# Graph block on one core: which edge blocks of the max aggregation are gathered, where its runs are turned, where the weighing stands, and gathers that leave out empty slots

### What is the reference?

```python
# second graph layer (node = layernorm(x), 625 x 256; bases are 128 wide)
bases = node @ W_bases
comb = node @ W_comb + b_comb
msg = bases[src]
agg_sym = segment_sum(msg * sym_w[:, None], dst, n)
agg_sum = segment_sum(msg, dst, n)
agg_max = segment_max(msg, dst, n)
aggregated = stack([agg_sym, agg_sum, agg_max], axis=1).reshape(n, 12, 32)
h = einsum('nhk,nkf->nhf', comb.reshape(n, 8, 12), aggregated).reshape(n, D) + conv_bias
# experts: 8 with hidden 1024 in the first layer, 64 with hidden 512 in the second
topk_logits, topk_idx = top_k(xf @ Wr + br, 2)
gates = softmax(topk_logits, axis=1)
for e in range(64):
    y = relu(xf @ W1[e] + b1[e]) @ W2[e] + b2[e]
    out = out + combine[:, e:e + 1] * y
```

### What was edited?

Of 41 blocks, 17 instead of 15 are formed by one-hot products, two of every five and blocks 36 and 40; 24 instead of 26 are gathered. One-hot tiles are built and source lists loaded at every fifth block. The eight weighings stand at blocks 6, 8, 11, 18, 22, 26, 30 and 34, before at 23, 25, ... 37. TensorE turns the runs of block b-2 ahead of the messages of block b, before behind them. From the third block of the first expert stage and the fifth of the second, the gathers take the list of the scatters, `goes`, in which empty slots point beyond the table, with a bounds check.

```diff
-MATCHED = [b for b in range(NMB) if b % 3 == 0 or b == NMB - 1]
+MATCHED = [b for b in range(NMB - 5) if b % 5 in (0, 2)] + [NMB - 5, NMB - 1]
...
+        WEIGH_AT = (6, 8, 11, 18, 22, 26, 30, 34)
...
-                    if b % 6 == 0 and b // 6 + 2 < NSET:
-                        sp.wait_ge(onehot_ready, b // 6 + 1)
-                        load_sources(b // 6 + 2)
+                    if b % 5 == 0 and b // 5 + 2 < NSET:
+                        sp.wait_ge(onehot_ready, b // 5 + 1)
+                        load_sources(b // 5 + 2)
...
+            def gather_held(dst, n, col, sem_):
+                pool.indirect_dma_start(dst, None, xn_rows[n].ap(),
+                                        bass.IndirectOffsetOnAxis(ap=goes[:, col:col + 1], axis=0),
+                                        bounds_check=2 * N - 1, oob_is_err=False).then_inc(sem_, 16)
...
-                        gather_rows(fx[:, b % 2, :], 0, b, fx_loaded[b % 2])
+                        (gather_rows if b < 2 else gather_held)(fx[:, b % 2, :], 0, b, fx_loaded[b % 2])
...
-                gather_rows(xe[s % 4], 1, s, xe_loaded[s % 4])
                 if s == 4:
                     pool.wait_ge(spots_out, 4)
+                (gather_rows if s < 4 else gather_held)(xe[s % 4], 1, s, xe_loaded[s % 4])
...
                 for b in range(NMB):
-                    messages(b)
                     if b >= 2:
                         turn_runs(b - 2)
+                    messages(b)
...
-                    if b and b % 6 == 0 and b // 6 + 1 < NSET:
-                        one_hot(b // 6 + 1)
+                    if b and b % 5 == 0 and b // 5 + 1 < NSET:
+                        one_hot(b // 5 + 1)
...
-                    if b in range(23, 39, 2):
-                        weigh((b - 23) // 2, (b - 23) // 2 + 1)
+                    if b in WEIGH_AT:
+                        weigh(WEIGH_AT.index(b), WEIGH_AT.index(b) + 1)
```

### What does the profiler show before the change?

One profiled execution on the slowest core, in us unless ns is written; L12 is line 12 of the kernel. 1 busy time (PEld: TensorE's weight loads), 2 busy tenths in 40 slices (PEclk: granted clock), 3 DMA queues, 4 the chain that ended last, 5 costly groups with the idle time before them and its releaser, 6 DMA issues.

```text
span 884.6 us, 13869 instructions
## 1 busy us (share of the span) xinstructions
PE 726.4 (82%) x5123; PEld 524.4 (59%) x5123; DVE 454.2 (51%) x1082; ACT 171.9 (19%) x384; POOL 224.2 (25%) x237
## 2 busy tenths in 40 slices
PE   2365977998999958999988788876798699999881
PEld 1254676787888735999954556643465245555441
DVE  7345878847557473311116256688747633333323
ACT  0310132222410002333311021111211012222110
POOL 4000000000000001233310777777120134444310
PEclk9998979999999976999999999998899889999996
DMA  3450020000000025899827256665419679999962
GB/s 105 96 175 1 2 95 1 2 1 1 1 2 1 2 99 195 272 320 318 295 90 264 82 140 187 173 178 156 139 26 411 211 254 402 402 404 402 403 264 89
DMA packets 82274, 147.33 MB, mean 167 GB/s; under 512 B 10413, under 2 KB 54989, under 8 KB 82195
## 3 DMA queue, kind: packets, MB, share of 16 engines
q1 hardware_dynamic: 67622, 115.08, 36.7%
q0 software_dynamic: 11408, 28.34, 11.2%
q10 hardware_dynamic: 3165, 2.88, 0.9%
HBM read 128.25 MB, written 21.47 MB: 169 GB/s over the span
## 4 chain that ended last, share of the span: by engine, by line
PE 60%; DVE 15%; DMA 10%; issue 3%; SPq 1%; POOL 1%; ACT 1%; DVEq 1%; POOLq 0%; ACTq 0%
PE ps L1259 6%; PE ps L1273 5%; PE ps L1582 5%; PE ps L1054 5%; PE ps L1420 5%; PE ps L1605 5%; PE ps L1081 4%; PE ps L909 4%; PE ps L865 3%; DVE arena L2664 2%; DMA arena<-in_L_ffn_W_dram 2%; DMA xn_rows<-xn_weights 2%; DVE arena L1870 2%; DMA yab<-in_L_ffn_W_dram 2%; PE ps L1027 2%
## 5 line engine op out<-in xcount | busy, mean ns | idle before, releaser
L747 POOL DMA_INDIRECT big<-xn_rows,spots x46 | 45.4, 988 | 407.2 <-DVE spots L2286 320.7
L1081 PE MATMUL ps<-big 125*128 125x144 bf16 x825 | 90.6, 236 | 15.2 <-issue 9.1
L1870 DVE TENSOR_TENSOR arena<-arena,ps 125x400 f32 x110 | 58.0, 527 | 81.9 <-PE ps L1083 69.0
L1081 PEld LDWEIGHTS ps<-big 125*128 125x128 bf16 x825 | 81.8, 104 | 20.5 <-issue 10.4
L1083 PE MATMUL ps<-big 125*128 125x64 bf16 x825 | 88.6, 200 | 1.8 <-issue 1.8
L1083 PEld LDWEIGHTS ps<-big 125*128 125x128 bf16 x825 | 79.7, 102 | 7.9 <-issue 4.9
L1870 DVE TENSOR_TENSOR big<-ps,b1cols 128x512 f32<-128x512 f32 x32 | 22.1, 692 | 103.6 <-PE ps L1591 103.6
L2664 DVE TENSOR_TENSOR_SCAN arena<-arena,ps 128x512 f32<-128x512 bf16 (+1 forms) x41 | 51.6, 1258 | 40.1 <-PE ps L1438 31.5
L1420 PE MATMUL ps<-arena,kept 125*128 125x512 bf16 (+1 forms) x225 | 56.3, 410 | 17.6 <-DVE arena L2664 16.2
L811 POOL DMA_INDIRECT mixw<-btab,srcs x56 | 55.8, 996 | 48.7 <-DMA btab<-yab 32.0
L865 PE MATMUL ps<-zerob 128*128 128x512 bf16 x243 | 59.6, 400 | 2.7 <-issue 2.2
(11 more groups left out here) (410 smaller groups left out, 1224.9 us busy)
## 6 DMA issues: line engine op xcount, KB each, us to landing
arena<-in_L_ffn_W_dram SPq DMA_DIRECT2D x56, 1024.0 KB, 11.2
arena<-in_L_ffn_W_dram POOLq DMA_DIRECT2D x12, 1024.0 KB, 6.5
rtab<-arena SPq DMA_DIRECT2D x40, 256.0 KB, 3.6
arena<-new_node SPq DMA_DIRECT2D x40, 128.0 KB, 3.2
rows<-in_L_ffn_W_dram SPq DMA_DIRECT2D x4, 1024.0 KB
mixw<-in_L_ffn_W_dram SPq DMA_DIRECT2D x4, 1024.0 KB, 19.5
turned<-in_L_ffn_W_dram SPq DMA_DIRECT2D x4, 1024.0 KB, 19.9
yab<-in_L_ffn_W_dram SPq DMA_DIRECT2D x4, 1024.0 KB
```

Source lines behind the costliest of these rows:

```text
L747: pool.indirect_dma_start(dst, None, xn_rows[n].ap(), bass.IndirectOffsetOnAxis(ap=spots[:, col:col + 1], axis=0)).then_inc(sem_, 16)
L1081: pe.matmul(psflat[:, at:at + K2 * WIN], ohs[:, s, u, t * TP:t * TP + 128], pieces[:, 0:K2 * WIN], start=first and t % 2 == 0, stop=False, ...
L1870: return v.tensor_tensor(out, p, q, op)
```

### What were the times without the change?

| | before |
|---|---|
| median of 3 runs | 884.73 us |
| the profiled execution's own time | 886.27 us |
| its span in the profile | 884.6 us |
| PE, PEld busy | 726.4, 524.4 us |
| DVE, ACT, POOL busy | 454.2, 171.9, 224.2 us |
| DMA traffic over the span | 147.33 MB |
| shares of the chain that ended last | PE 60%, DVE 15%, DMA 10%, issue 3% |

### What was predicted before the run?

The max stage was taken as bound by TensorE and VectorE waited for in turn, the last expert stage by full DMA and nearly full TensorE. 884.7 - 9 (max stage) - 4 (expert stage) gave about 872 us, range 862 to 881.

### Did it help?

Slower: a run takes 0.69% more time than it did.

The changed kernel takes 890.61 us (median of 6 runs, 888.23 to 895.20) where the kernel before takes 884.87 us: a ratio of 1.0069, 95% interval 1.0044 to 1.0093. It is slower by 0.7%.

The account below looks back on a forecast made before the run.

Parts of the forecast that it names:

- The turn ahead of the messages: Max stage: turning runs before the messages takes 0.44 us per product out of the chain the scans wait for; credited 7 us.
- The way to end slower: Max stage: turn waits for copy and store of earlier runs, late stores delay products; about 893 us, slower given chance 0.06.
- the two credits of 7 us: Max stage: 7 us saved by the turn ahead and 7 us by moving half of the weighings to the first half.
- The weighings: Max stage: half of them, about 3 us each, move to the first half, where TensorE is the busy engine; credited 7 us.
- The two products more: Max stage: 3 us of TensorE each, plus 2 us of VectorE for one-hot tiles, mostly hidden; about 5 us against the gain.
- The gathers of GpSimd: Max stage: one gather every 1.31 us, 5.2 us a block; 24 blocks end near 614 us, so not the limit.
- The expert stage: Last expert stage: skipping empty slots saves 5.5 us of transfers, but TensorE can give back only 4.67 us; taken as -4 us.

### Why was the prediction wrong?

The forecast was 872 us, 862 to 881. Measured were 890.61 us beside 884.87 us before, a ratio of 1.0069 (1.0044 to 1.0093).

**The main cause.** In the max stage the messages of each of the 41 blocks come by a one-hot product of 15 matmuls on TensorE or by gathers, VectorE scans them, and TensorE turns the result. This stage lost more than the last expert stage gained: in the two traces 7.7 us up to the first sum with the maxima, against 4.0 us. It lost them in its first 13 blocks, where the scan of block 12 comes 69.4 us after the first scan, against 58.7 us before, 10.7 us later. In these blocks TensorE, VectorE and ScalarE also do the attention's projections, keys and values, all in fixed orders, and three parts of the change put more on that one chain: the turn of runs ahead of the messages, the weighings at blocks 6, 8 and 11, and products at blocks 2, 5, 7, 10 and 12 instead of 3, 6, 9 and 12. The first 4.4 us, up to the scan of block 7, go with the products: with the weighings moved back they are still there (4.6 us), and with the products back at every third block they are gone. No single part carries the whole loss. With the turn put back alone the ratio to before was 1.0079, with the weighings put back alone 1.0071, with the products put back alone 1.0062. The traces show other waits left in each: with the turn put back TensorE was still idle for 5.2 us before a turn behind the key exponentials, with the products put back for 7.5 us.

**The turn ahead of the messages, credited with 7 us: it gave nothing in the measured time.** This is the first step that failed. Before, the scans sat idle for 31.5 us until the turn of earlier runs was done, and this was taken for time that the turn costs. Put ahead, the scans waited for the products instead (34.9 us in all against 32.9 us): the waiting moved from one line to another. In the kernel before with nothing but the turn moved ahead, the time rose by 4.9 us, 0.56%. TensorE stood 6.35 us before a turn whose buffer was to be freed by ScalarE's copy of earlier runs, that copy stood in ScalarE's order behind the exponentials of the attention's keys, and a product that could have run stood behind the turn. With the exponentials moved behind two more copies the ratio was 1.0000 (0.9982 to 1.0018), so the 4.9 us hang on that wait, as far as moving the exponentials does nothing by itself (it was not tried without the turn). Its scans even ran up to 2.9 us ahead of before, until a second wait of the same kind, 3.54 us before a turn whose copy stood behind a square root of ScalarE, took that back.

**The way to end slower, put at 893 us: named, but priced wrongly.** The prediction had named copies and stores of earlier runs as what a turn ahead of the messages waits for. It put the lateness on the stores; the largest single wait was for a copy behind the exponentials. Late stores had a part as well: 6.3 of the 13.5 us that the turns waited for copies in the changed kernel, all behind 616 us, and none before the change. That 893 us is near 890.61 us is luck, as its terms don't add up to it: 2 us at half of 17 products are 17 us, two products at 4.93 us are 9.9 us, and 884.7 us with both is 911.6 us, or 897.6 us with the two credits of 7 us left in.

**The weighings, credited with 7 us for moving into the half where TensorE is the busy engine: they gave nothing.** With the new blocks the ratio is 1.0069 with the weighings spread and 1.0071 with all of them late, so the term is wrong by 7 us in the kernel that was forecast. With 15 products at every third block and the turn ahead, spreading them cost 0.46 points, about 4 us, and with the exponentials later 0.92 points, about 8 us (each from two kernels that differ in the weighings and the expert gathers, with the gathers' measured 0.40% taken off). VectorE is the less busy engine there, but the chain passes through it at every block: two operations of 1.5 us between two scans hold up what TensorE needs next. At the attention's values TensorE was idle for 3.84 us behind a weighing, and for 1.03 us without one.

**The two products more, priced at 5 us with their one-hot tiles: the size stays open, and their place was missed.** With two matmuls left out of each of the 17 products, 34 matmuls or 7.3 us of TensorE less, the ratio fell from 1.0069 to 1.0036, 2.9 us, but the intervals of the two overlap. Where the products stand mattered more. With products at every third block, the one of block 9 fills TensorE while the other two engines work on the keys. In the new pattern blocks 8 and 9 are gathered, a product stands right behind the key projections instead, and the one-hot tiles built at block 5 hold those projections up by 3.24 us. With the exponentials later in both, the new pattern has a ratio of 1.0168 and the old one 1.0052. As the change is, the new pattern lost 7.0 us up to the scan of block 12 and gave 9.1 us after it, in traces whose granted clocks there were 0.96 (new) and 0.88 (old).

**The gathers of GpSimd: right.** They were said not to be the limit; they waited 19.3 us for TensorE to free their tiles instead.

**The expert stage, 4 us: right.** From the first product to that of the last pair it takes 141.4 us instead of 145.4 us, and the new gathers alone made the kernel 3.5 us faster (0.9960, 0.9942 to 0.9978). The bound was rightly TensorE's 4.67 us of missing work, not the 5.5 us of transfers saved.

**What stays open.** The parts don't add up, so how the 10.7 us divide among the three in the changed kernel isn't settled; the runs give each one's price only beside certain others. The new products alone and the spread weighings alone were never run. The traces hold 2.0 of the 5.7 us of the loss, and the second half of the stage gained 4.1 us in a trace whose granted clock there was 0.96 against 0.89; that the usual execution has this gain isn't shown. Why moving the key exponentials made the changed kernel as slow as 899.21 us is explained by its trace only in part: the value projection waits 4.39 us for the keys, and 3.1 us more pass behind the last scan. The slower of its executions had the lower granted clocks, down to 0.914; whether that is a cause or follows from more waiting isn't shown. The late stores of runs were not tested by themselves.

The Trainium skill, in "Perfetto Trace Analysis", section "Optimization Strategies", advises to optimize the engines that block the critical path when TensorE waits for others. The runs agree, with the addition that the blocking engine here was ScalarE, busy 19% of the span, and that it blocked by its order and not by its work: moving its exponentials behind two copies took the kernel with the turn ahead from a ratio of 1.0056 to 1.0000.

### What carries over to other kernels?

Idle time in front of an instruction names its last releaser, not a saving: ask what releases it next once that one is gone, and credit only the difference. When a step is put ahead of another on an in-order engine, list everything it waits for, through the queues of the other engines (here a copy behind an exponential), since all of that now holds the step behind it too. Idle time of an engine is not free to fill where the chain passes through that engine between two steps: here eight fillers of 3 us, spread over a chain that alternates at every block, cost 4 to 8 us in one pattern of blocks and gained nothing in the other. Long independent work (a product beside the keys) should stand where the other engines are busy. And before a credit is taken from one trace, look at its granted clock beside those of the other executions.

### What did the runs show of the hardware?

A product of 15 matmuls takes 3.24 to 3.41 us, but 4.93 to 6.17 us in four places behind 2.2 to 3.1 us of idle TensorE in the trace of before, and 5.45 us behind 6.35 us of idle and a turn in the kernel with the turn ahead alone. Within such a product the weight loads come 0.43 us apart at first, at a granted clock of 0.50; in the 3.41 us products the matmuls come 0.216 us apart, at 1.00. In the trace of the changed kernel all full products but one take 3.4 us, its 255 matmuls of this line are busy 56.6 us in all where the 225 of before are busy 56.3 us, and the mean granted clock is 0.943 against 0.936. The Trainium skill, in "TensorE: Matmul & The Clock Gate", section "What's actually happening", has two levels, 1.2 GHz when idle and 2.4 GHz when busy. The spacing of 0.43 and 0.216 us agrees. In the changed kernel's profiled execution two products more cost TensorE nearly no busy time. The same 255 matmuls were busy 58.5 us in the trace with the turn put back and 61.3 us in the one with the weighings put back, where the mean granted clocks were 0.932 and 0.925.

A gather that leaves out rows by the bounds check takes GpSimd no less time: 1.03 us each in the changed kernel, against 0.99 us for whole gathers before. What it saves is DMA traffic: with the new gathers alone 144.27 MB instead of 147.33 MB over the span.
